# First product of the experts as three products of rounded parts, with the second bias added at the eviction

**Profile.** How to read it: one execution, slowest core, us unless ns; L and a number is a source line. 1 busy time by engine, 2 the same in 40 slices (tenths; PEclk the granted TensorE clock), 3 DMA queues, 4 the chain that set the end, 5 groups by cost and what they waited for, 6 DMA issues and landing times. The chain is left out here.

```text
span 2066.8 us, 28681 instructions
## 1 busy us (share of the span) xinstructions
PE 1762.1 (85%) x9483; PEld 1213.1 (59%) x9484; DVE 1025.2 (50%) x2020; ACT 664.7 (32%) x920; POOL 179.8 (9%) x239
## 2 busy tenths in 40 slices
PE   4999699999882899577999999999988629999990
PEld 3887465666572577345555555555556617777770
DVE  6664646455441222244767866876785412222223
ACT  5662123222220222021655555565551201111110
POOL 1000000000004000400000000000000071000045
PEclk9998669787665899667999999999996559999995
DMA  5450000000033111100000000000000941111123
GB/s 116 112 123 0 12 1 0 0 0 0 1 85 95 32 33 32 50 11 0 1 1 0 0 0 0 0 0 0 0 0 24 279 159 52 32 32 32 32 73 91
DMA packets 70370, 78.15 MB, mean 38 GB/s; under 512 B 6836, under 2 KB 59767, under 8 KB 70330
## 3 DMA queue, kind: packets, MB, share of 16 engines
q1 hardware_dynamic: 63420, 64.10, 11.6%
q0 software_dynamic: 6912, 13.58, 2.2%
HBM read 47.87 MB, written 29.79 MB: 38 GB/s over the span
## 5 line engine op out<-in xcount | busy, mean ns | idle before, releaser
L928 PE MATMUL a_ps_ring<-a_kmix,a_q_masked 102*92 102x368 f32 x768 | 253.7, 475 | 14.5 <-ACT a_kmix L1015 8.1
L1677 PE MATMUL ffn_ps_hid<-ffn_w,ffn_xt 96*128 (+1 forms) x632 | 224.7, 498 | 0.6 <-issue 0.6
L1727 ACT ACTIVATE ffn_hid<-ffn_ps_hid 128x768 f32<-128x768 f32 x79 | 64.1, 811 | 454.0 <-PE ffn_ps_hid L1677 454.0
L1088 DVE SCALAR_TENSOR_TENSOR a_mid<-a_maps,a_conv_wide,a_mid 92x368 f32<-92x368 f32 x336 | 200.9, 598 | 11.9
L1045 ACT ACTIVATE a_maps<-a_ps_ring 92x736 f32<-92x736 f32 x192 | 149.7, 780 | 118.0 <-PE a_ps_ring L928 118.0
L928 PEld LDWEIGHTS a_ps_ring<-a_kmix,a_q_masked 102*92 102x92 f32 x768 | 116.8, 159 | 118.4 <-issue 32.4
L1694 PE MATMUL ffn_ps_y<-ffn_w,ffn_hidT 128*128 x948 | 167.2, 326 | 2.5 <-DVE ffn_hidT L1739 2.5
L903 PE MATMUL a_ps_ring<-xT,a_kmixT 96*96 (+3 forms) x512 | 164.9, 474 | 0.0
L1677 PEld LDWEIGHTS ffn_ps_hid<-ffn_w,ffn_xt 96*128 96x128 f32 (+1 forms) x632 | 116.8, 195 | 68.4 <-issue 7.2
L1694 PEld LDWEIGHTS ffn_ps_y<-ffn_w,ffn_hidT 128*128 128x128 f32 x948 | 152.2, 190 | 3.5 <-issue 2.9
L1735 DVE COPY ffn_xt<-ffn_ps_x_turned 96x256 f32<-96x256 f32 x79 | 33.2, 421 | 213.0 <-PE ffn_ps_x_turned L1665 213.0
(11 more groups left out here) (237 smaller groups left out, 2578.5 us busy)
## 6 DMA issues: line engine op xcount, KB each, us to landing
x_half<-in_x SPq DMA_DIRECT2D x16, 1035.0 KB, 6.9
ffn_x_tile<-ffn_sorted_x SPq DMA_DIRECT2D x79, 96.0 KB, 1.9
ffn_sorted_y<-ffn_y SPq DMA_DIRECT2D x79, 96.0 KB, 1.7
ffn_sorted_x<-zeros SPq DMA_DIRECT2D x1, 5088.0 KB, 18.6
ffn_sorted_y<-zeros SPq DMA_DIRECT2D x1, 5088.0 KB, 21.1
ffn_w<-in_L_ffn_W SPq DMA_DIRECT2D x2, 2304.0 KB
ffn_w<-in_L_ffn_W SPq DMA_DIRECT2D x8, 576.0 KB
ffn_sorted_x<-zeros SPq DMA_DIRECT2D x1, 2496.0 KB, 10.3
```

Source lines behind the costliest of these rows:

```text
L928: mm = pe.matmul(ring[job % 2][0:NN, j, 0:O1 * N], qm[:, p // 3, p % 3, b, :], kmix[:, p // 3, b, :, :], start=True, stop=True)
L1088: ins = dve.scalar_tensor_tensor(out=mid[p % 2][:, :, :], in0=m[:, :, o, :], scalar=const(p, W2 + o), in1=mid[p % 2][:, :, :], op0=ALU.mul ...
L1677: mm = pe.matmul(psH[s][:, half, 0:F // 2], xt[s][0:r, k, :], w1[k][0:r, :, :].rearrange("c e f -> c (e f)")[:, bass.ds(e * F + half * (F ...
```

**Starting point.**

| what | before |
|---|---|
| median of 3 runs | 2068.2 us |
| profiled execution, its own time | 2068.56 us |
| its span in the trace | 2066.8 us |
| TensorE busy in the span, granted clock over the whole span | 1762.1 us (85%), 0.863 |
| VectorE, ScalarE busy | 1025.2 us (50%), 664.7 us (32%) |
| first instruction of the experts' block, layer 0 and layer 1 | 677.94 us, 1686.28 us |
| first turn of a tile on TensorE, layer 0 and layer 1 | 679.95 us, 1689.08 us |
| first and last start of the first product's matmuls | 682.1 us, 2013.8 us |
| 1750 to 1800 us: TensorE busy, VectorE, ScalarE, granted clock | 50.00, 14.85, 6.49 us, 1.00 |

**Reference program.**

```python
# layer 0, C = 192, H = 768, E = 4: one expert per token
h = gelu(einsum('tc,ech->eth', xt, w1) + b1[:, None, :], approximate=False)
out_all = einsum('eth,ehc->etc', h, w2) + b2[:, None, :]
out = take_along_axis(out_all, expert[None, :, None], axis=0)[0]
# layer 1, C = 192, F = 768, E = 8: two experts per token, weighted
h = relu(x_flat @ W1[e] + b1[e])
y = h @ W2[e] + b2[e]
out = out + weights[:, e:e + 1] * y
```

**Modification.** Operands of type float32r are products of parts rounded by a copy with ScalarE; the low part is what the rounding left, made by a subtraction on VectorE. Each product of x and w1 becomes low x times high w, high x times low w, and high x times high w, summed in the same PSUM bank. All experts' w1 are split once at the start of `run_experts`; the low part is written over w1, and the high part goes to space of its own in layer 0 and over the space of the turned activations in layer 1, which are for that laid out as one tile. Each tile's x is split at its eviction, by ScalarE and then VectorE. The bias b2 is loaded to all 128 partitions and added by VectorE at the eviction of the second product, and the seventh product falls away. VectorE reads the tile's expert into a register for that. The embedding, which already works with such parts, is not changed by the diff, but for the place of its output.

```diff
--- before.py
+++ after.py
@@ -42,9 +42,15 @@
 Q3 = 3
 ROWS = [128, 128, GT - 256]
 RT = G * Q3
+ACTS = max(4 * TOK, 2 * 8 * F)
+
 
 TILES0 = (TOK + 4 * 127) // 128
 TILES1 = (2 * TOK + 8 * 127) // 128
+
+
+def base(nc):
+    return (nc.sbuf_base + 31) // 32 * 32
 
 
 def seg(block):
@@ -1260,9 +1266,22 @@
         sorted_y = nc.dram_tensor(f"{name}_sorted_y", (tiles * 128, C), F32, kind="Internal").ap()
         with ExitStack() as outer:
             sb0 = lambda n, shape, dt=F32: outer.enter_context(nc.sbuf_tensor(f"{name}_{n}", shape, dt))
-            w1 = [sb0(f"w1_{k}", [97, E, F]) for k in range(2)]
+            w1, w1_at = [], []
+            for k in range(2):
+                w1_at.append(base(nc))
+                w1.append(sb0(f"w1_{k}", [97, E, F]))
             w2 = sb0("w2", [128, E, FC, C])
-            b2 = sb0("b2", [1, E, C])
+            b2 = sb0("b2", [128, E, C])
+            if last:
+                high_at = [self.acts_at + 4 * E * F * k for k in range(2)]
+            else:
+                high_at = []
+                for k in range(2):
+                    high_at.append(base(nc))
+                    sb0(f"w1_space{k}", [97, E, F])
+
+            w1_high = [nc.alloc_sbuf_tensor_at(f"{name}_w1_high{k}", [97, E, F], F32R, offset=high_at[k]) for k in range(2)]
+            w1_low = [nc.alloc_sbuf_tensor_at(f"{name}_w1_low{k}", [97, E, F], F32R, offset=w1_at[k]) for k in range(2)]
             pos = [sb0(f"pos{t}", [128, RT], U32) for t in range(TOPK)]
             weight = [sb0(f"weight{t}", [128, RT]) for t in range(TOPK)]
             expert_of = sb0("expert_of", [128, tiles], I32)
@@ -1275,7 +1294,7 @@
             early = (x_rows, load_need, gather_need)
             self.route(name, E, TOPK, tiles, gate_w, gate_b, centre, pos, weight, expert_of, h_rows, sorted_x, sorted_y, early,
                        (w1, w2, b2, w1_d, b1_d, w2_d, b2_d, weights_in))
-            self.run_experts(name, E, tiles, func, w1, w2, b2, expert_of, weights_in, sorted_x, sorted_y,
+            self.run_experts(name, E, tiles, func, w1, w1_high, w1_low, w2, b2, expert_of, weights_in, sorted_x, sorted_y,
                              pos, early)
             self.gather(name, TOPK, pos, weight, h_rows, x_rows, sorted_y)
 
@@ -1346,7 +1365,7 @@
                 sp.dma_start(w1[1][CA:CA + 1, :, :], b1_d.rearrange("(a e) f -> a e f", a=1)).then_inc(weights_in, 16)
                 for e in range(E):
                     sp.dma_start(w2[:, e, :, :], w2_d[e].rearrange("(q p) c -> p q c", p=128)).then_inc(weights_in, 16)
-                sp.dma_start(b2[:, :, :], b2_d.rearrange("(a e) c -> a e c", a=1)).then_inc(weights_in, 16)
+                sp.dma_start(b2[:, :, :], b2_d.rearrange("(a e) c -> a e c", a=1).to_broadcast([128, E, C])).then_inc(weights_in, 16)
                 if TOPK == 2:
 
                     sp.dma_start(sorted_y.rearrange("(t p) c -> p t c", p=128),
@@ -1559,7 +1578,7 @@
                     step(dve.tensor_copy(need_f[:, 0:2], need_i[:, :]))
                     step(dve.tensor_scalar(gather_need[:, :], need_f[:, 0:2], 16.0, 16.0, ALU.mult, ALU.add))
 
-    def run_experts(self, name, E, tiles, func, w1, w2, b2, expert_of, weights_in, sorted_x, sorted_y, pos, early):
+    def run_experts(self, name, E, tiles, func, w1, w1_high, w1_low, w2, b2, expert_of, weights_in, sorted_x, sorted_y, pos, early):
 
         nc = self.nc
         BODY = (tiles - 2) // 2
@@ -1569,7 +1588,8 @@
             ps = lambda n, shape: ctx.enter_context(nc.psum_tensor(f"{name}_ps_{n}", shape, F32))
             sem = lambda n: self.semaphore(ctx, f"{name}_{n}")
             x_in_buf = [sb(f"x_tile{s}", [128, C]) for s in range(2)]
-            xt = [sb(f"xt{s}", [97, 2, 128]) for s in range(2)]
+            xt_high = [sb(f"xt_high{s}", [97, 2, 128], F32R) for s in range(2)]
+            xt_low = [sb(f"xt_low{s}", [97, 2, 128], F32R) for s in range(2)]
             hid = [sb(f"hid{s}", [128, F]) for s in range(2)]
             hidT = sb("hidT", [128, FC, 128])
             y = [sb(f"y{s}", [128, C]) for s in range(2)]
@@ -1577,7 +1597,8 @@
             psX, psY = ps("x_turned", [128, 2, 256]), ps("y", [128, 2, 256])
             psH = [ps(f"hid{s}", [128, 2, 512]) for s in range(2)]
             psT = ps("hid_turned", [128, 2, 512])
-            ones_made = sem("ones_made")
+            ones_made, w1_rounded, w1_split = sem("ones_made"), sem("w1_rounded"), sem("w1_split")
+            x_rounded = [sem(f"x_rounded{s}") for s in range(2)]
             x_in = [sem(f"x_in{s}") for s in range(2)]
             x_turned = [sem(f"x_turned{s}") for s in range(2)]
             x_kept = [sem(f"x_kept{s}") for s in range(2)]
@@ -1633,8 +1654,6 @@
 
             @block.gpsimd
             def _(pool):
-                for s in range(2):
-                    pool.memset(xt[s][CA:CA + 1, 1, :], 1.0).then_inc(ones_made, 1)
                 if gather_need is None:
                     return
 
@@ -1674,9 +1693,10 @@
                     for half in range(2):
                         for k in range(2):
                             r = CA + k
-                            mm = pe.matmul(psH[s][:, half, 0:F // 2], xt[s][0:r, k, :],
-                                           w1[k][0:r, :, :].rearrange("c e f -> c (e f)")[:, bass.ds(e * F + half * (F // 2), F // 2)],
-                                           start=(k == 0), stop=(k == 1))
+                            for n, (x, w) in enumerate(((xt_low, w1_high), (xt_high, w1_low), (xt_high, w1_high))):
+                                mm = pe.matmul(psH[s][:, half, 0:F // 2], x[s][0:r, k, :],
+                                               w[k][0:r, :, :].rearrange("c e f -> c (e f)")[:, bass.ds(e * F + half * (F // 2), F // 2)],
+                                               start=(k == 0 and n == 0), stop=(k == 1 and n == 2))
                     mm.then_inc(h_done[s], 1)
 
                 def turn_hidden(n, s):
@@ -1691,14 +1711,14 @@
                     pe.wait_ge(y_kept[1 - s], n + 1 + s)
                     pe.wait_ge(t_kept[s], n + 1)
                     for q in range(FC):
-                        pe.matmul(psY[:, s, 0:C], hidT[:, q, :],
-                                  w2[:, :, :, :].rearrange("p e q c -> p (e q c)")[:, bass.ds(e * (FC * C) + q * C, C)],
-                                  start=(q == 0), stop=False)
-                    pe.matmul(psY[:, s, 0:C], self.ones[0:1, 0:128], b2[:, :, :].rearrange("a e c -> a (e c)")[:, bass.ds(e * C, C)],
-                              start=False, stop=True).then_inc(y_done[s], 1)
+                        mm = pe.matmul(psY[:, s, 0:C], hidT[:, q, :],
+                                       w2[:, :, :, :].rearrange("p e q c -> p (e q c)")[:, bass.ds(e * (FC * C) + q * C, C)],
+                                       start=(q == 0), stop=(q == FC - 1))
+                    mm.then_inc(y_done[s], 1)
 
                 pe.wait_ge(weights_in, 16 * (4 + E))
-                pe.wait_ge(ones_made, 2)
+                pe.wait_ge(ones_made, 4)
+                pe.wait_ge(w1_split, 2 * E)
                 turn_x(0, 0)
                 pe.wait_ge(x_kept[0], 1)
                 turn_x(0, 1)
@@ -1722,17 +1742,41 @@
 
             @block.scalar
             def _(act):
-                def step(n, s):
+                act.wait_ge(weights_in, 16 * (4 + E))
+                for k in range(2):
+                    for e in range(E):
+                        act.activation(w1_high[k][0:CA + k, e, :], w1[k][0:CA + k, e, :], ACT.Copy).then_inc(w1_rounded, 1)
+
+                def round_x(n, s):
+                    act.wait_ge(x_turned[s], n + 1)
+                    act.activation(xt_high[s][0:CA, :, :], psX[0:CA, s, :].rearrange("c (k p) -> c k p", k=2), ACT.Copy)\
+                       .then_inc(x_rounded[s], 1)
+
+                def step(n, s, more=True):
                     act.wait_ge(h_done[s], n + 1)
                     act.activation(hid[s][:, :].rearrange("p (a f) -> p a f", a=2), psH[s][:, :, 0:F // 2], func).then_inc(h_kept[s], 1)
-
-                over_tiles(act, 0, step, tiles // 2, tiles)
+                    if more:
+                        round_x(n + s, 1 - s)
+
+                round_x(0, 0)
+                round_x(0, 1)
+                step(0, 0, False)
+                with act.Fori(0, BODY) as i:
+                    step(i, 1, False)
+                    round_x(i + 1, 0)
+                    step(i + 1, 0, False)
+                    round_x(i + 1, 1)
+                for t in range(2 * BODY + 1, tiles):
+                    if t + 1 < tiles and t + 1 >= 2 * BODY + 2:
+                        round_x((t + 1) // 2, (t + 1) % 2)
+                    step(t // 2, t % 2, False)
 
             @block.vector
             def _(dve):
                 def keep_x(n, s):
-                    dve.wait_ge(x_turned[s], n + 1)
```

(25 more changed lines are left out.)

**Estimate beforehand.** TensorE was taken to bound both expert stages, so 0.90 us less per tile over 79 tiles saves 71 us and splitting w1 costs 22: 2068.2 - 71 + 22 = 2019 us, range 2002 to 2045 us.

**Outcome.** The edit saved 2.9% of the run time.

| what | before | after |
|---|---|---|
| median of 4 runs each | 2068.47 us (2066.84 to 2078.72) | 2010.04 us (2006.11 to 2012.28) |
| ratio, 95% interval | | 0.9705 (0.9671 to 0.974) |
| profiled execution, its span | 2068.56, 2066.8 us | 2012.28, 2010.5 us |
| median on another chip | 2078.97 us (11 runs, 2063.73 to 2085.18) | 2016.65 us (6 runs, 1991.48 to 2018.73) |
| ratio there, 95% interval | | 0.9689 (0.9637 to 0.9741) |

The changed kernel is 3% faster.

The account below looks back on a forecast made before the run.

Parts of the forecast that it names:

- The first product in float32r: Expert stages, each tile: 12 float32r records at 0.176 us replace 8 at 0.32, so 2.11 us for 2.59, 0.48 less.
- The 97-row products: In the experts' first product: a pace above 0.176 us per record was named as a milder way to miss.
- The one-row bias product: Expert stages, each tile: removing it saves 0.42 us of its 0.52 us on TensorE, as the change of operands stays.
- The splitting of w1: Before each layer's first tile: chains of 8 and 16 pieces start it 8 and 14 us later, 22 us lost.
- The table load: On the splitting chain before the first tile: counted within the 8 and 14 us of delay, without its own size.
- Everything else per tile hidden under TensorE: Expert tiles: the extra link in x (ScalarE, then VectorE) and VectorE's register load run under TensorE's 5.2 us per tile.
- The forecast way to slower: Second product's eviction: a register load over 2.4 us delays the hidden values' eviction; tile stays 6.1 us, kernel 2090 us.

**Why the prediction was right.**

The kernel was forecast at 2019 us, in a range of 2002 to 2045, and takes 2010.04 us: the direction and the size were right. The main cause is that TensorE bounds the experts' stages (busy 230.00 us of the 230 from 1710 to 1940 us, at a granted clock of 1.00, before and after), and the change takes 1.15 us of its work off each of 79 tiles (6.09 to 4.93 us), 91 us in all; of these, the traces show 28.2 and 61.0 us in the two stages from their first tile on. 18.5 us of that go to splitting the weights. The other steps, one by one:

- **The first product in float32r, forecast 0.48 us less per tile, right in its sum, and that in part by luck.** With only the product in split parts, and the one-row bias product kept, a tile took 5.61 us, 0.47 less. But the product itself gave 0.39 (2.59 to 2.20 us), as its first record takes 0.26 us to the next start and not 0.176; the other 0.08 came from the hidden turns ahead of it (0.71 to 0.63 us), which the forecast left as they were. The pace was rightly taken from the embedding's products of the same type, 0.169 us for 368 columns, 0.176 by columns for 384; it is 0.175 us. The 97-row products run at it too.
- **The one-row bias product, forecast 0.42 us per tile, is the term that was mis-sized.** It was taken as part of its slot of 0.52 us, the time from its start to that of the next product, on the argument that the change of operands stays with whatever comes next. With only the bias moved to the eviction a tile took 5.42 us, so it was worth 0.67: the whole slot, and 0.14 more in the slots ahead of it and behind it. Over 79 tiles the miss is 20 us, and this cheap-looking half, 53 us, gives nearly three times what the first product gives net, 19 us.
- **The splitting of w1, forecast 22 us, right in kind and 3.5 us too dear.** The first tiles start 6.2 and 12.3 us later. The chain is VectorE's, as forecast, at 0.87 us a piece in place of 0.96. The table load that was counted ahead of it comes only after it, on ScalarE, with the first activation function (at 702.66 us, for 1.28 us; TensorE's first turn is at 700.00).
- **Everything else per tile hidden under TensorE, right.** The extra link in each x and VectorE's register load, some 1 us ahead of the eviction, leave TensorE without a gap. The hidden values' eviction behind them ends 0.6 us before TensorE needs it, so this margin is not wide. The forecast way to slower needed a register load of 2.4 us.
- **Nothing was forecast outside the experts, and there the profiled run lost 15 us.** The first attention layer took 310.5 us from its first shift of scores to its last, against 295.4. It needs no change to come about: the kernel before, run again unchanged on another chip, took 316.4 us there, with a granted clock of 0.73 in place of 0.80 over the same 300 us, while VectorE's instructions kept their 728 ns. TensorE's clock flips between its two levels in this stage, and how long it spends at each differs from run to run. On one chip too the time goes with the clock: 11 runs of the kernel before went from 2063.73 us at a mean granted clock of 0.861 to 2085.18 us at 0.851.

So a sum of 91 - 18.5 = 72 us met an attention layer that was short in the profile of before. That the forecast gain of 49 us and the measured one of 58 are so close is luck: the undersized bias term and the attention's 15 us have opposite signs. On another chip, in 11 and 6 runs, the medians differ by 62.3 us. Whether the last 10 us up to 72 are scatter, or the change makes long attention stages more frequent, was not settled. Some of the record speaks for the second. With only the activations laid out as one tile, one run of ten took less than 2070 us, against nine of 19 of the kernel before on the same chip; the medians, 2077.79 us against 2079.72, hide this, as the runs of the kernel before fall into two groups, below 2070 and from 2079.72 us up. And of ten runs of the changed kernel on two chips only one had a granted clock above 0.85 (1991.48 us at 0.858). By an estimate, 71 us of work at full clock less in the kernel before's 2067 us at 0.863 gives just this, 1996 us at 0.858.

**What to carry to other kernels.**

In a stage that TensorE bounds, count products by their slots from start to start, not by their rows or multiplications: here a product of one row and 192 columns took 0.52 us, more than the 0.34 us of one with 128 rows, and the eviction, which has to be made anyway, added the bias in the same 0.36 us that it took before. The register load that comes with it, about 1 us, costs nothing only as long as VectorE has the time. The pace of products of split parts is best read from one that the same kernel already has, with the first of a group counted apart (0.26 us here for 0.175); and the splitting of weights, if it waits in front of the first tile, has to be paid by the number of tiles behind it (0.77 us per piece against 0.47 us per tile here, with 24 pieces and 79 tiles). Before a difference in a stage that the change doesn't touch is explained, run the kernel before once more, and look at how its runs are spread and not at their median alone.

**What the runs showed of the hardware.**

Each of the two records of the one-row product takes 0.26 us to the next start, for 192 columns, where the records of the 128-row products of the same 192 columns follow each other every 0.17 us. Why was not tested.

The first attention layer has TensorE 95 to 97% busy from 250 to 550 us, and its granted clock still changes between 1.2 and 2.4 GHz. The level fell while TensorE was busy: in one profile it fell between 332 and 336 us, with TensorE busy all the time from 324 us on, and was 0.50 of full from 336 to 374 us, with TensorE busy 37.98 of 38 us. In two profiles of one kernel, on two chips, the granted clock of these 300 us was 0.80 and 0.73 on average, and the kernel took 18 us longer with the lower one; 11 unchanged runs of it on one chip lay between 2063.73 us, at a granted clock of 0.861, and 2085.18 us, at 0.851. The Trainium skill, in "TensorE: Matmul & The Clock Gate", section "What's actually happening", says that the number of matmuls run cold, which is at the lower level, differs between runs of one kernel, as the gate's watch doesn't start anew with the kernel. The runs agree in that the time at the lower level differs between them; whether this is the reason, none of them shows. It also puts the price of the ramp to full clock below 1% of a typical kernel's span. Here the level falls again and again within one stage, and the spread of these 11 runs alone is 21.45 us of 2078.97, or 1.0%.
